# Two graph stages: every tile of rows gathered by GpSimd, with SyncE's loops of single-row loads taken out

**Trace summary.** How to read it: one execution, slowest core, us unless ns; L and a number is a source line. 1 busy time by engine, 2 the same in 40 slices (tenths; PEclk the granted TensorE clock), 3 DMA queues, 4 the chain that set the end, 5 groups by cost and what they waited for, 6 DMA issues and landing times. The chain is left out here.

```text
span 4617.5 us, 86521 instructions
## 1 busy us (share of the span) xinstructions
PE 3613.0 (78%) x20836; PEld 3126.6 (68%) x20836; DVE 1810.4 (39%) x6710; ACT 1090.4 (24%) x2322; POOL 3133.6 (68%) x3282
## 2 busy tenths in 40 slices
PE   1988788877888778878996277877778887877788
PEld 1977788777887777877885155655656665656666
DVE  6544445454545444445666112222222222222222
ACT  3111111111111111114663022222222222222222
POOL 4777777777777777761222777777777777777771
PEclk7777767677766777678998588888888888889889
DMA  6444444444444444432112544444444444444441
GB/s 190 115 125 123 125 123 121 125 123 124 123 123 122 125 123 125 123 113 72 48 48 77 159 117 130 122 130 123 125 127 126 128 125 129 122 129 123 131 122 37
DMA packets 252250, 544.96 MB, mean 118 GB/s; under 512 B 67245, under 2 KB 120880, under 8 KB 252054
## 3 DMA queue, kind: packets, MB, share of 16 engines
q0 software_dynamic: 153040, 424.00, 33.3%
q10 hardware_dynamic: 50316, 66.06, 4.3%
q1 hardware_dynamic: 48698, 53.01, 3.8%
HBM read 482.51 MB, written 60.30 MB: 118 GB/s over the span
## 5 line engine op out<-in xcount | busy, mean ns | idle before, releaser
L1756 POOL DMA_INDIRECT ring<-table,index x1591 | 1518.0, 954 | 505.7 <-issue 470.7
L720 POOL DMA_INDIRECT ring<-xn,index x1564 | 1483.7, 949 | 481.9 <-issue 467.8
L852 PE MATMUL bank<-spare,ring 128*128 128x64 f32 x6448 | 1035.7, 332 | 382.8 <-DMA ring<-xn,index 345.5
L852 PEld LDWEIGHTS bank<-spare,ring 128*128 128x128 f32 x6448 | 1002.7, 246 | 407.1 <-issue 306.5
L1956 PE MATMUL bank<-ring,acc 128*32 128x264 f32 x3232 | 325.7, 571 | 357.3 <-DMA ring<-table,index 333.7
L1826 ACT ACTIVATE ework<-bank,bn 128x256 f32<-128x256 f32 x800 | 408.4, 561 | 621.6 <-PE bank L1977 439.1
L1956 PEld LDWEIGHTS bank<-ring,acc 128*32 128x32 f32 x3232 | 131.7, 152 | 506.5 <-DMA ring<-table,index 260.9
L1977 PE MATMUL bank<-acc,wa 128*128 (+1 forms) x1600 | 419.4, 408 | 47.1 <-ACT acc L1817 47.1
L955 DVE TENSOR_TENSOR cells<-cells,bank 128x128 f32 x812 | 234.1, 288 | 509.9 <-PE bank L852 427.2
L743 ACT COPY spare<-bank 128x256 f32<-128x256 f32 x101 | 37.6, 372 | 1662.1 <-PE bank L867 1662.1
L2128 DVE TENSOR_TENSOR acc<-iota,off 128x512 f32<-128x512 f32 x102 | 70.9, 695 | 912.2 <-PE bank L1965 901.1
(11 more groups left out here) (274 smaller groups left out, 3295.1 us busy)
## 6 DMA issues: line engine op xcount, KB each, us to landing
ring<-table SPq DMA_DIRECT2D x3200, 1.0 KB
ring<-xn SPq DMA_DIRECT2D x3072, 1.0 KB
ring<-table,index POOLq DMA_INDIRECT x1591, 2.8
ring<-xn,index POOLq DMA_INDIRECT x1588
sums<-acc ACTq DMA_DIRECT2D x101, 132.0 KB
sums<-spare ACTq DMA_DIRECT2D x101, 128.0 KB
acc<-sums ACTq DMA_DIRECT2D x25, 264.0 KB
table<-frow SPq DMA_DIRECT2D x24, 264.0 KB, 3.0
```

Of the source, the lines that this page charges most:

```text
L720: pool.indirect_dma_start(ring[:, m * BT + t, :], None, k.xn_d, bass.IndirectOffsetOnAxis(ap=index[m][:, t:t + 1], axis=0)).then_inc(got[m ...
L852: ins = pe.matmul(win[q][:, t, h * CELLS:(h + 1) * CELLS], ring[:, m * BT + q * QUAD + t, h * P:(h + 1) * P], onehot[:, q * QUAD + t, :], ...
L1756: pool.indirect_dma_start(ring[:, par * BT + t, :], None, k.table1_d, bass.IndirectOffsetOnAxis(ap=index[par][:, t:t + 1], axis=0)).then_i ...
```

**Starting point.**

- median of three executions: 4620.33 us (4620.07 to 4623.68)
- the profiled execution's own time: 4619.35 us
- its span in the profile: 4617.5 us
- mean granted TensorE clock: 0.807 of full speed
- TensorE busy: 3613.0 us (78%)
- GpSimd busy: 3133.6 us (68%)
- VectorE busy: 1810.4 us (39%)
- ScalarE busy: 1090.4 us (24%)
- first graph stage, gathers: 58 to 2060 us
- second graph stage, gathers: 2521 to 4524 us

**Task.**

```python
# first graph layer (8 relations, block-diagonal weights)
msg = h[edge_src] * edge_norm[:, None]
agg = segment_sum(msg, edge_rel * N + edge_dst, num_segments=R * N)
out = einsum('rnbi,rbio->nbo', agg.reshape(R, N, 8, 32), W)
# second graph layer (8 heads)
e = alpha_src[row] + alpha_dst[col]
e_exp = exp(e - segment_max(e, col)[col])
att = e_exp / (segment_sum(e_exp, col)[col] + 1e-16)
out = segment_sum(att[:, :, None] * x_proj[row], col)
# all of it
x = x + graph0(layernorm(x)); x = x + ffn0(layernorm(x))
x = x + graph1(layernorm(x)); x = x + ffn1(layernorm(x))
```

**Patch.** In both stages GpSimd gathers all 16 tiles of every batch. SyncE's loops that load single rows are gone, with their semaphores and the waits on them, the extra slot of the second ring, and the list of byte places with its load, its scaling on ScalarE and its store. The diff, cut to its core:

```diff
 # first graph stage, SyncE
-            def rows(n):
-                first = (BT * (4 * n + 3) + BT - 1) * P
-                sp.dma_start(sources[:], g["src"][cols(first, P)].rearrange("(a e) -> a e", a=1)).then_inc(src_read, 16)
-                sp.wait_ge(src_read, 16 * n)
-                past_waits(sp, k)
-                for c in range(0, P, BT):
-                    _, node = nc.values_load_multi_w_load_instructions(
-                        sources[0:1, c:c + BT], engines=[sp.engine], min_val=0, max_val=N - 1,
-                        skip_runtime_bounds_check_because="a source is a node's number")
-                    if c == 0:
-                        sp.wait_ge(summed, 4 * QUADS * n)
-                        past_waits(sp, k)
-                    for e in range(BT):
-                        sp.dma_start(ring[c + e:c + e + 1, 4 * BT - 1, :], k.xn_d[cols(node[e], 1), :]
-                                     ).then_inc(rowed, 16)
-            sp.sem_inc(rowed, 1)
...
-            with sp.Fori(1, BATCHES // 4) as n:
-                rows(n)
 # first graph stage, GpSimd
-                by_sp = m == 3 and not first
-                for t in range(max(early, 0), tiles - by_sp):
+                for t in range(max(early, 0), tiles):
 # first graph stage, TensorE
-                if m == 3 and q == QUADS - 1:
-                    pe.wait_ge(got[m * QUADS + q], 16 * ((QUAD - 1) * n + QUAD))
-                    pe.wait_ge(rowed, 16 * P * n + 1)
-                else:
-                    pe.wait_ge(got[m * QUADS + q], 16 * QUAD * (n + 1))
+                pe.wait_ge(got[m * QUADS + q], 16 * QUAD * (n + 1))
 # stage between, SyncE and ScalarE
-                if isinstance(s, int) and s == 2:
-                    sp.wait_ge(place_made, 1)
-                    sp.dma_start(k.place1_d.rearrange("(q e) -> q e", q=P), place_i).then_inc(place_stored, 16)
...
-            sp.dma_start(place_i, g["src"][0:LISTED * P].rearrange("(q e) -> q e", q=P)).then_inc(place_load, 16)
...
-                if isinstance(s, int) and s == 1:
-                    act.wait_ge(place_load, 16)
-                    act.activation(place_i, place_i, ACT.Copy, scale=float(ROW1_BYTES)).then_inc(place_made, 1)
 # second graph stage
-        ring = a.sb("ring1", [P, 2 * BT + 1, ROW1])
+        ring = a.sb("ring1", [P, 2 * BT, ROW1])
...
         def tile_at(par, m, t):
-            return 2 * BT if m == 3 and t == BT - 1 else par * BT + t
+            return par * BT + t
 
         def wait_rows(eng, par, half, m, n, t):
-            if t < BT - 1 or par == 0:
-                eng.wait_ge(got[par * BT + t], 16 * half + 16 + had[par * BT + t])
-            elif m == 1:
-                eng.wait_ge(got[par * BT + t], 16 * n + 16 + had[par * BT + t])
-            else:
-                eng.wait_ge(rowed, 16 * P * n + 16 * P)
+            eng.wait_ge(got[par * BT + t], 16 * half + 16 + had[par * BT + t])
 # second graph stage, SyncE
-            rows(0)
-            with sp.Fori(1, BATCHES // 4) as n:
-                rows(n)
 # second graph stage, GpSimd
-            gather(3, 1, BT - 1)
+            gather(3, 1, BT)
             with pool.Fori(1, BATCHES // 4) as n:
-                for m in range(3):
+                for m in range(4):
                     gather(4 * n + m, m % 2, BT)
-                gather(4 * n + 3, 1, BT - 1)
```

More of the change, by code:

```diff
@@ L29 @@
 I32 = mybir.dt.int32
-U8 = mybir.dt.uint8
 P = 128
@@ L95 @@
 ROW1 = D + HEADS
-ROW1_BYTES = 4 * ROW1
-LISTED = E // (BT * P) * BT
-assert LISTED * P <= E
 BIG = 1.0e38
@@ L664, in gnn0 @@
         stored = a.sem("x1_stored")
-        sources, src_read, rowed = a.sb("sources0", [1, P], I32), a.sem("src_read0"), a.sem("rowed0")
         g_ready, g_based, g_dve, g_pe, g_fetched, g_turned, g_taken, g_kept = (
@@ L897, in batch @@
                         if t % QUAD == 0:
-                            if m == 3 and t == BT - QUAD:
-                                pe.wait_ge(got[m * QUADS + t // QUAD], 16 * ((QUAD - 1) * n + QUAD))
-                                pe.wait_ge(rowed, 16 * P * n + 1)
-                            else:
-                                pe.wait_ge(got[m * QUADS + t // QUAD], 16 * QUAD * (n + 1))
+                            pe.wait_ge(got[m * QUADS + t // QUAD], 16 * QUAD * (n + 1))
                         at = BT * b + t
@@ L1242, in ffn0 @@
         grown_made = a.sem("f_grown")
-        place_i = k.spare[:, 0:LISTED].bitcast(I32)
-        place_load, place_made, place_stored = (a.sem(f"f_place_{n}") for n in ("load", "made", "stored"))
         block = ctx.enter_context(nc.Block())
@@ L1280, in _ @@
             sp.dma_start(wp[:, :, 0:D], g["L1_gnn_W"].rearrange("(h p) d -> p h d", p=P)).then_inc(w_load, 16)
-            sp.dma_start(place_i, g["src"][0:LISTED * P].rearrange("(q e) -> q e", q=P)).then_inc(place_load, 16)
             pair_steps(sp, step)
-            sp.wait_ge(place_stored, 16)
             for par in range(2):
@@ L1568, in gnn1_ffn1 @@
         wa, wb, wo = (a.sb(n, [P, X, H, D]) for n in ("wa", "wb", "wo"))
-        ring = a.sb("ring1", [P, 2 * BT + 1, ROW1])
-        places, places_read, rowed = a.sb("places1", [1, P], I32), a.sem("places_read1"), a.sem("rowed1")
-        bytes_d = k.table1_d.rearrange("n d -> (n d)").bitcast(U8).rearrange("(a n) -> a n", a=1)
+        ring = a.sb("ring1", [P, 2 * BT, ROW1])
         wr = a.sb("wr1", [P, H, X])
@@ L1713, in load @@
                 sp.dma_start(y[:, jp, :, :], group_rows(k.x2_all, j)).then_inc(y_load, 16)
[L1715 to L1730, removed]
             for i, n in enumerate(names):
@@ L1881, in batch @@
                 by_tile = alpha.rearrange("p (h t) -> p t h", h=HEADS)
[L1882 to L1886, removed]
+                act.copy(by_tile, ring[:, par * BT:(par + 1) * BT, D:ROW1]).then_inc(alpha_c, 1)
                 if tiles == BT:
@@ L2362, in build @@
         k.ends_d, k.both_d = dram("ends_d", (TPAD, 2)), dram("both_d", (TPAD,))
-        k.place1_d = dram("place1_d", (LISTED * P,), I32)
         k.base_d, k.base_f_d = dram("base_d", (TPAD,), I32), dram("base_f_d", (TPAD,))
@@ L2371, in build @@
         k.had = [16 * QUAD * (BATCHES // 4 + (t * QUAD < LAST_TILES)) if t < 4 * QUADS else 0 for t in range(2 * BT)]
-        k.had[4 * QUADS - 1] -= 16 * (BATCHES // 4 - 1)
         k.wload, k.padded = a.sem("wload0"), a.sem("padded")
```

**After the run.** The edit cost 1.3% of the run time.

The changed kernel takes 4684.57 us (median of six executions, 4681.03 to 4685.2); the kernel before, measured beside it, takes 4621.45 us. The ratio is 1.0134, with a 95% interval of 1.0121 to 1.0147: slower by 63 us.

The account below looks back on a forecast made before the run. GpSimd, issuing gathers without slack, was taken to set the pace in both graph stages: 4620.3 us before, + 61.7 us for 49 more gathers, - 1 us for the list of places = 4681 us, range 4671 to 4688.

Parts of the forecast that it names:

- 30.2 and 31.5 us: Both graph stages: added gathers on GpSimd, 24 x 1.257 us in stage one and 25 x 1.259 us in stage two.
- the idle column: GpSimd in both stages: little waiting beside its own issue, 8.5 us on TensorE in one, 35.0 us on index in two.
- the steady part: Part of the stages where the other engines don't wait for SyncE, so removing 3072 + 3200 row loads gives nothing back.
- 61.7: Both graph stages together: the time added by 24 and 25 more gathers, 30.2 + 31.5 us, with no slack to hide them.
- the 1 us that the prediction took back for the list: List of places: its 1.5 us scaling on ScalarE, its load and store lie beside other work; 1 us subtracted.
- The strongest way to the other side: Steady part: row loads hold gathers back by over 22 ns each, ending at 4611 us or below; not slower: 0.01 faster, 0.02 within 0.2%.

**Why the prediction was right.**

**The main cause.** In both graph stages GpSimd issues gathers back to back, one each 1.25 us (0.946 us of instruction and 0.30 us of issue), and TensorE waits for the rows that they bring. The change gives it 24 + 25 = 49 more gathers, and 49 x 1.26 = 62 us is the loss: 4621.45 us became 4684.57 us, 63 us more, where the prediction said 4681 us. With stage one alone changed the kernel lost 30.8 us, with stage two alone 30.7 us, against 30.2 and 31.5 us forecast for them. With all tiles gathered by GpSimd but SyncE's loops kept, into a place that nobody reads, it lost 64.9 us; so the gathers alone are enough for the loss.

**That GpSimd and not TensorE is full.** The forecast went by the idle column: the gathers of before waited 0.30 us for their own issue, almost never for a free slot, while TensorE stood 345.5 us in stage one waiting for rows. It held. A gather made 46 ns shorter in stage one (64 rows in place of 128) made the kernel 72 us faster, where 1548 gathers times 46 ns are 71 us. TensorE, 80% busy there, neither hid the added gathers nor held back the shorter ones. Nor is TensorE's clock the cause. It was busy for 21 us more in the changed kernel, at a mean granted clock of 0.803 against 0.807, but with half the rows in a gather it was granted 0.802 and the kernel took 4612.42 us.

**That SyncE's loop was off the path.** In the trace of before SyncE spends 62 us on issuing the 128 row loads of one tile, fifty times what GpSimd takes. Yet they cost the kernel almost nothing: with the loops taken out and nobody loading those tiles the time was 3.4 us lower, inside its noise (ratio 0.9995, 0.9986 to 1.0005), and with the loops added to the changed kernel, into a place that nobody reads, it was 1.8 us higher, inside the noise too. The prediction said so for the steady part, and rightly so limited it. At the start of stage two the chain of the kernel before does run through SyncE: its row loads for its first tile go out from 2559 to 2611 us, and TensorE waits 23.5 us for them. Yet no gather from 2524 to 2640 us waits more than 0.31 us, so GpSimd never fell behind for it. The change takes this wait away, and that gives nothing back: handing over stage two on top of stage one added 32.3 us (63.1 less 30.8), not less than its 25 gathers.

**The small terms.** The gathers account for slightly less than forecast and other stretches for slightly more. Between first and last gather the two stages grew by 58.7 us, not 61.7. Of these 3 us, 2.3 are busy time: the mean gather came out 1.1 ns shorter in stage two and 0.3 ns in stage one. Single profiles scatter by as much: with stage one alone changed, stage two still had its row loads and its mean was 952 ns, against 954 before. The other 4.3 us of growth lie before, between and after the stages, and they too are of the size by which profiles differ. Over the eight profiles the first gather starts at 99.6 to 101.2 us. From the last gather of stage one to the first of stage two it is 462.5 to 466.0 us in the four that have the list of places, and 462.1 to 466.4 us in the four that don't. So the 1 us that the prediction took back for the list doesn't show. That the forecast came within 4 us is in part luck: it was 3 us high on the gathers, 4.3 us low on the other stretches and 1 us low for the list, and the kernel before took 1 us more beside the changed one than the 4620.3 us that the sum started from.

**The strongest way to the other side.** The prediction named a contention of 22 ns a gather from the row loads, and gave it little because gathers with no row load in flight already took 0.95 us. The medians put it at 1 ns a gather or less (3.4 and 1.8 us over some 3200 gathers). The interval of the kernel in which nobody loads SyncE's tiles leaves room for 6.5 us, 2 ns a gather, and not for 22.

**What a gather's cost is made of.** Half the bytes left a gather at 944 ns and the kernel at 4684.3 us; half the rows made it 900 ns. If it goes linearly, which two points can't show, the 128 rows account for an estimated 92 ns of the 946 and the rest is by the instruction. The Trainium skill, "DMA: Bandwidth & Descriptors", section "Anatomy of one DMA — SWDGE (gpsimd) path", calls descriptor generation small and variable and says that one can emit many descriptors before the incremental cost shows. The 46 ns for 64 rows agree with that. What this kernel pays for is the other 0.9 us of the instruction, and no run here shows what they are made of. The Trainium skill, "Perfetto Trace Analysis", section "DMA Optimizations", says that where descriptor generation is the bottleneck, spreading the DMAs over the engines that can issue them may help. This case agrees as far as the issuing engine is the bottleneck: undoing such a spreading cost 63 us. That it is the descriptors isn't shown, since half the rows took off only 46 ns.

**What to carry to other kernels.**

When one engine issues back to back, its only idle time is its own issue, and the others wait for what it issues, each instruction given to it costs its full interval at the end, and each one taken away gives it back, however low its share of the whole span. Multiply the count by the interval. Work that is fifty times dearer on an idle engine is still the better bargain: 62 us of SyncE a tile bought 1.25 us of GpSimd. It has an end, too: in the kernel before SyncE starts on a new tile each 79 us (1027.7, 1106.7, 1185.4 us), so one tile in 64 already takes 62 of its 79 us. Before trying to make gathers cheaper ask what they cost by: here half the bytes saved 2 ns and half the rows 46 ns of 946, while a gather less saves its whole 1.25 us.

**What the runs showed of the hardware.**

A gather's instruction is nearly fixed in length. An indirect gather of 128 rows of 1024 bytes holds GpSimd for 946 ns, of 128 rows of 512 bytes for 944 ns, of 64 rows of 1024 bytes for 900 ns; of 128 rows of 1056 bytes again for 946 ns. The next one starts 0.30 us later in all four. Halving the bytes took the stage's traffic from 121 to 69 GB/s and left the pace at 400 gathers in 500 us. SyncE issues a single-row load in 225 ns, and the 128 of a tile, with the reading of the node numbers into registers, in 62 us.
